# An attention and MLP block in two layers on eight cores: first weights repeated on chip, the last MLP by quarters, another pairing of heads, new tables of order

## The edit

The first self-attention weights (Aq, Ak) come once, in the first pack; two copies on VectorE and two on ScalarE repeat their columns four times, where two packs brought repeated columns before. The last MLP is split in four stages of 128 hidden columns, each with a PSUM bank of its own among the score banks, where it was two of 256. In layer L a unit holds two heads of one group, where it held one head of each of two groups, and the last half job is weighed in two pieces, one group after the other. The tables of places, warm matmuls, transfers, shifts on ScalarE and banks have new entries. In GpSimd's list the second residual of the last norm stands ahead of the inverse root.

```diff
 PACKS = {
-    "start": [("xT0", S), ("q0", P), ("k0", P), ("columns", 31)],
-    "start1": [("q1", P), ("k1", P)],
-    "start2": [("q2", P), ("k2", P), ("q3", P), ("k3", P)],
+    "start": [("xT0", S), ("Aq", D), ("Ak", D), ("columns", 31)],
     "values": [("Av", D), ("identity", P)],
     "cross": [("cT0", S), ("Ck", D), ("Cq", D), ("Cv", D)],
-    "second": [("xT1", S), ("cT1", S), ("Ak", D), ("Aq", D)],
+    "second": [("xT1", S), ("cT1", S)],
     "late": [("Lk", D), ("Lv", D), ("Ao", D), ("Co", D), ("w1", F), ("w2", F)],
     "last": [("Lq", PARTS * D), ("Lo", D), ("fc1", F), ("fc2", F)],
 }
 
-UNDER = {"start1": ("last", 0), "start2": ("last", 2 * P)}
+REPEATED_BY = {"vector": (0, 2), "scalar": (1, 3)}
 NC = F // P
 
...
 
 PLACES = {
     "tensor": {
-        -3: [("first0", "A", 0), ("qk", "A", 1), ("first1", "A", 0), ("first2", "A", 0)], -2.75: [("qk", "C", 1)],
-        -2.5: [("first3", "A", 0)], -1.75: [("v", "A", 0)], 0.5: [("qk", "C", 0)], 3.25: [("v", "C", 1)],
-        3.5: [("v", "A", 1)], 4.25: [("v", "C", 0)], 7.25: [("kT", "K", 0)], 10: [("fin", "A", 0)],
-        11: [("kT", "K", 1)], 15: [("oT", "A", 0)], 16: [("oproj", "A", 0)], 17.25: [("fin", "C", 0)],
-        18.5: [("oT", "C", 0)], 19.25: [("k", "L", 0)], 20.25: [("oproj", "C", 0)], 21.25: [("ffT", "F", 0)],
-        21.5: [("ff1_0", "F", 0)], 22: [("ff1_1", "F", 0)], 23: [("ff2", "F", 0)], 23.5: [("v", "L", 0)],
-        27: [("fin", "A", 1)], 27.25: [("qT", "Q", 0)], 28: [("q_0", "L", 0)], 29: [("q_1", "L", 0)],
-        30.5: [("oT", "A", 1)], 32.5: [("oproj", "A", 1)], 33: [("fin", "C", 1), ("oT", "C", 1)],
-        33.5: [("oproj", "C", 1), ("k", "L", 1)], 34.5: [("ffT", "F", 1)], 35: [("ff1_0", "F", 1)],
-        35.25: [("ff1_1", "F", 1)], 36.25: [("ff2", "F", 1)], 38: [("v", "L", 1)], 38.5: [("qT", "Q", 1)],
-        39.5: [("q_0", "L", 1)], 40.25: [("q_1", "L", 1)], 41: [("fin", "L", 0)], 43: [("oT", "L", 0)],
-        44.25: [("oproj", "L", 0)], 47.5: [("nT", "N", 0)], 49: [("fin", "L", 1), ("fc1_0", "N", 0)],
-        49.25: [("oT", "L", 1), ("oproj", "L", 1)], 49.5: [("fc1_1", "N", 0), ("fc2", "N", 0), ("nT", "N", 1),
-        ("fc1_0", "N", 1), ("fc1_1", "N", 1), ("fc2", "N", 1)],
+        -3: [("first0", "A", 0), ("first1", "A", 0), ("qk", "A", 1), ("first2", "A", 0)], -2.75: [("v", "A", 0)],
+        -2.5: [("qk", "C", 0), ("first3", "A", 0)], -1.5: [("v", "C", 1)], 0: [("qk", "C", 1)], 7: [("v", "A", 1)],
+        10.5: [("v", "C", 0)], 12: [("fin", "A", 0)], 13.25: [("kT", "K", 1)], 15.25: [("oT", "A", 0)],
+        16.5: [("oproj", "A", 0)], 18: [("fin", "C", 0)], 18.25: [("kT", "K", 0)], 19: [("oT", "C", 0)],
+        20: [("oproj", "C", 0)], 20.25: [("k", "L", 0)], 21.25: [("ffT", "F", 0)], 21.5: [("ff1_0", "F", 0)],
+        22: [("ff1_1", "F", 0)], 24.25: [("ff2", "F", 0)], 24.5: [("v", "L", 0)], 25.25: [("fin", "A", 1)],
+        27: [("oT", "A", 1)], 27.25: [("qT", "Q", 0)], 27.5: [("q_0", "L", 0)], 30.25: [("oproj", "A", 1)],
+        32.25: [("q_1", "L", 0)], 33: [("fin", "C", 1)], 33.25: [("oT", "C", 1), ("oproj", "C", 1)],
+        34: [("k", "L", 1)], 34.25: [("ffT", "F", 1), ("ff1_1", "F", 1), ("ff1_0", "F", 1)], 34.5: [("ff2", "F", 1)],
+        39: [("v", "L", 1)], 39.25: [("qT", "Q", 1)], 39.5: [("q_0", "L", 1)], 40.25: [("q_1", "L", 1)],
+        40.5: [("fin", "L", 0)], 41.5: [("oT", "L", 0)], 44.25: [("oproj", "L", 0)], 46.5: [("nT", "N", 0)],
+        47.5: [("fc1_2", "N", 0)], 48.25: [("fc1_0", "N", 0)], 48.5: [("fc1_1", "N", 0)], 49: [("fin", "L", 1),
+        ("fc1_3", "N", 0)], 49.25: [("oT", "L", 1), ("oproj", "L", 1), ("fc2", "N", 0), ("nT", "N", 1)],
+        49.5: [("fc1_0", "N", 1), ("fc1_1", "N", 1), ("fc1_2", "N", 1), ("fc1_3", "N", 1), ("fc2", "N", 1)],
     },
...
     "scalar": {
-        -3: [("parts0", "A", 0)], -1: [("qk", "A", 1)], 0: [("parts1", "A", 0), ("parts2", "A", 0)],
-        0.25: [("qk", "C", 1)], 0.5: [("parts3", "A", 0), ("v", "A", 0)], 1.25: [("qk", "C", 0)],
-        1.5: [("v", "C", 1)], 3.5: [("v", "A", 1)], 4.25: [("widen", "A", 1)], 4.5: [("v", "C", 0)],
...
-        49: [("oT", "L", 1), ("gelu_0", "N", 0)], 49.25: [("gelu_1", "N", 0)], 49.5: [("nT", "N", 1),
-        ("gelu_0", "N", 1), ("gelu_1", "N", 1)],
+        -3: [("parts0", "A", 0), ("parts1", "A", 0), ("qk", "A", 1), ("parts2", "A", 0)], -2: [("qk", "C", 0),
+        ("v", "A", 0)], -1: [("parts3", "A", 0)], 2.5: [("v", "C", 1)], 4.5: [("qk", "C", 1)], 7: [("v", "A", 1)],
+        10.5: [("v", "C", 0)], 12: [("widen", "A", 1)], 13: [("kT", "K", 1)], 15: [("oT", "A", 0)],
...
+        41.5: [("oT", "L", 0)], 46.25: [("nT", "N", 0)], 49: [("gelu_0", "N", 0), ("oT", "L", 1)],
+        49.25: [("gelu_2", "N", 0), ("gelu_3", "N", 0), ("gelu_1", "N", 0)], 49.5: [("nT", "N", 1),
+        ("gelu_0", "N", 1), ("gelu_1", "N", 1), ("gelu_2", "N", 1), ("gelu_3", "N", 1)],
...
     "vector": {
-        -3: [("first0", "A", 0), ("parts0", "A", 0), ("qk", "A", 1), ("first1", "A", 0), ("identity", "I", 0),
-        ("first2", "A", 0), ("parts1", "A", 0), ("stats", "K", 0), ("parts2", "A", 0)], -2: [("qk", "C", 1),
-        ("first3", "A", 0)], 1: [("parts3", "A", 0), ("qk", "C", 0)], 4: [("stats", "K", 1)], 5: [("norm", "K", 0)],
-        10: [("norm", "K", 1)], 11: [("fin", "A", 0)], 17: [("oproj", "A", 0)], 18: [("fin", "C", 0),
-        ("norm", "A", 0)], 20: [("oproj", "C", 0)], 21: [("norm", "C", 0), ("k", "L", 0)], 23: [("ff1_1", "F", 0)],
...
-        41: [("q_1", "L", 1), ("fin", "L", 0)], 45: [("oproj", "L", 0)], 46: [("norm", "N", 0), ("fin", "L", 1)],
-        49: [("oproj", "L", 1), ("norm", "N", 1), ("fc2", "N", 0), ("fc2", "N", 1)],
+        -3: [("first0", "A", 0), ("first1", "A", 0), ("parts0", "A", 0), ("parts1", "A", 0), ("identity", "I", 0),
+        ("qk", "A", 1), ("first2", "A", 0), ("parts2", "A", 0)], -2: [("qk", "C", 0)], -1: [("first3", "A", 0)],
+        1: [("parts3", "A", 0)], 5: [("stats", "K", 1)], 9: [("qk", "C", 1)], 12: [("stats", "K", 0),
+        ("norm", "K", 1)], 13: [("fin", "A", 0)], 15: [("norm", "K", 0)], 17: [("oproj", "A", 0)],
+        18: [("fin", "C", 0), ("norm", "A", 0)], 20: [("oproj", "C", 0)], 21: [("norm", "C", 0), ("k", "L", 0)],
...
+        40: [("q_0", "L", 1)], 41: [("q_1", "L", 1), ("fin", "L", 0)], 44: [("oproj", "L", 0)],
+        47: [("norm", "N", 0)], 49: [("fin", "L", 1), ("oproj", "L", 1), ("norm", "N", 1), ("fc2", "N", 0),
+        ("fc2", "N", 1)],
...
 KEEP_WARM = {
-    ("first1", "A", 0): 3, ("qT", "Q", 1): 4, ("fc1_0", "N", 1): 2, ("ffT", "F", 1): 3, ("v", "L", 1): 2,
-    ("fin", "L", 1): 2, ("qk", "C", 1): 2, ("nT", "N", 0): 1, ("fin", "C", 1): 2, ("first3", "A", 0): 2,
-    ("v", "L", 0): 1, ("qT", "Q", 0): 1, ("oT", "C", 0): 1, ("v", "C", 0): 2, ("qk", "A", 1): 1, ("oT", "C", 1): 3,
-    ("kT", "K", 1): 1, ("first0", "A", 0): 2, ("fc1_1", "N", 0): 3, ("q_1", "L", 1): 3, ("oproj", "L", 1): 2,
+    ("qT", "Q", 1): 2, ("fc1_0", "N", 1): 2, ("ffT", "F", 1): 1, ("v", "C", 0): 1, ("qk", "A", 1): 4,
+    ("first0", "A", 0): 2, ("v", "A", 1): 1, ("fc2", "N", 0): 1, ("v", "C", 1): 6, ("first2", "A", 0): 5,
+    ("oproj", "C", 0): 2, ("fin", "L", 0): 1, ("fc1_3", "N", 0): 3, ("oproj", "C", 1): 1, ("oT", "A", 1): 2,
+    ("oT", "L", 0): 1, ("k", "L", 1): 2,
 }
 
 TRANSFERS = [
-    ("pack", "start"), ("pack", "second"), ("pack", "start2"), ("pack", "start1"), ("row", "mask_A0"),
-    ("pack", "values"), ("row", "c0"), ("pack", "cross"), ("bias", "A", 0), ("bias", "A", 1), ("bias", "C", 0),
-    ("row", "c1"), ("bias", "A", 2), ("row", "mask_A1"), ("bias", "A", 3), ("bias", "C", 1), ("stack", "qk", "C", 0),
-    ("bias", "C", 2), ("stack", "qk", "A", 1), ("bias", "C", 3), ("pack", "late"), ("row", "x0"), ("row", "vectors"),
-    ("row", "x1"), ("stack", "qk", "C", 1), ("row", "mask_L1"), ("row", "mask_L0"), ("pack", "last"),
+    ("pack", "start"), ("pack", "cross"), ("pack", "second"), ("pack", "values"), ("row", "mask_A0"),
+    ("bias", "A", 0), ("row", "c1"), ("bias", "A", 3), ("bias", "A", 1), ("bias", "A", 2), ("bias", "C", 0),
+    ("bias", "C", 1), ("stack", "qk", "C", 0), ("bias", "C", 2), ("row", "c0"), ("bias", "C", 3),
+    ("stack", "qk", "A", 1), ("row", "mask_A1"), ("row", "x0"), ("pack", "late"), ("row", "vectors"),
+    ("stack", "qk", "C", 1), ("pack", "last"), ("row", "mask_L1"), ("row", "mask_L0"), ("row", "x1"),
     ("stack", "k", "L", 0), ("stack", "k", "L", 1),
 ]
 
 SHIFTED_BY_SCALAR = [
-    5, 10, 14, 15, 20, 22, 24, 26, 27, 35, 38, 40, 43, 46,
+    1, 6, 9, 21, 22, 36, 37, 43, 46,
 ]
 LEAD_A = 2
 START = UNITS * JOBS.index(("L", 1))
 
-AT_ONCE = range(2 * len(JOBS))
+LAST_HALF = 2 * len(JOBS) - 1
 FIRST_STEP, LAST_STEP = -LEAD_S, N_UNITS + 1
...
-BESIDE_HEADS, WHOLE, IN_TURN_BANKS, IN_SCORE_BANKS = 0, 1, (2, 3), (4, 5)
...
+def place(u, n):
+
+    w = u % HALF_UNITS
+    return (w % 2 * PAIR + n, w // 2) if JOBS[u // UNITS][0] == "L" else (w, n)
+
+
+def head(u, n):
+    j, at = place(u, n)
```

(102 more changed lines are left out.)

## What the kernel has to compute

```python
att = mha(x, x, x, sa_*, mask=mask1, bias=fside)            # A
out = layernorm(att + x)
att = mha(x, ctx, ctx, ca_*, bias=attn_2d_bias)             # C: its query is x as well
out = layernorm(att + out)
ff  = relu(relu(out @ w1 + b1) @ w2 + b2)                   # F
x   = layernorm(ff + out)

q = layernorm(x) @ q_w;  k, v = split(layernorm(ctx) @ kv_w)   # Q, K
att = softmax(where(mask0, -max, q @ k.T * 8 ** -0.5)) @ v     # L
x = x + att @ proj_w + proj_b
x = x + gelu(layernorm(x) @ fc1 + fc1_b) @ fc2 + fc2_b         # N
```

## Where the time went without the edit

| | before |
|---|---|
| time, median of 3 runs | 109.9 us (109.61 to 110.05) |
| the profiled execution's own time | 108.62 us |
| its span on the slowest core (core 5) | 106.8 us |
| spans of the eight cores | 101.9 to 106.8 us |
| busy: TensorE, VectorE, ScalarE, GpSimd | 90.6, 68.2, 60.6, 50.6 us |
| granted TensorE clock, slowest core | 1.000 |

### One profiled run, no edit

One profiled execution on the slowest core, in us unless ns is written; L12 is line 12 of the kernel. 1 busy time (PEld: TensorE's weight loads), 2 busy tenths in 40 slices (PEclk: granted clock), 3 DMA queues, 4 the chain that ended last, 5 costly groups with the idle time before them and its releaser, 6 DMA issues.

```text
span 106.8 us, 2735 instructions; the slowest of 8 cores (101.9 to 106.8 us)
## 1 busy us (share of the span) xinstructions
PE 90.6 (85%) x943; PEld 66.6 (62%) x943; DVE 68.2 (64%) x311; ACT 60.6 (57%) x135; POOL 50.6 (47%) x115
## 2 busy tenths in 40 slices
PE   5989798699898359998999999986999869888781
PEld 2547284486686137685898777555887557746570
DVE  2145979996946059699978959679751689503501
ACT  5034546487776068378567957354567358744650
POOL 2003032995785038936916787737440288900300
DMA  2999899358968999500340000001700000000010
GB/s 55 210 276 294 267 340 286 143 103 212 304 193 216 313 353 351 210 5 0 78 128 0 0 0 6 0 0 17 180 6 0 0 3 6 0 0 0 0 31 25
DMA packets 7037, 12.32 MB, mean 115 GB/s; under 512 B 1264, under 2 KB 5104, under 8 KB 7024
## 3 DMA queue, kind: packets, MB, share of 16 engines
q1 hardware_dynamic: 7024, 12.14, 39.8%
HBM read 8.60 MB, written 0.13 MB: 82 GB/s over the span
## 4 chain that ended last, share of the span: by engine, by line
PE 46%; DVE 18%; DMA 13%; SPq 7%; ACT 6%; issue 5%; POOL 1%; DVEq 0%
PE turn_bank L472 10%; DVE shifted L648 9%; DMA bias_c<-in_bias_cross 8%; PE head_bank L494 8%; SPq L408 6%; DMA pack_second<-in_pack_second 5%; PE score_bank L453 4%; PE stage_bank L544 3%; PE stage_bank L529 2%; PE stage_bank L591 2%; PE head_bank L591 2%; PE stage_bank L512 2%; ACT probsT L812 2%; PE stage_bank L506 2%; PE head_bank L544 1%
## 5 line engine op out<-in xcount | busy, mean ns | idle before, releaser
L812 ACT ACTIVATE probsT<-turn_bank 128x512 f32<-128x512 f32 x48 | 28.1, 596 | 12.4 <-PE turn_bank L472 12.2
L472 PE MATMUL turn_bank<-pack_values,shifted 128*128 128x128 f32 x192 | 28.0, 277 | 1.6 <-POOL shifted L930 0.9
L472 PEld LDWEIGHTS turn_bank<-pack_values,shifted 128*128 128x128 f32 x192 | 21.2, 141 | 5.1 <-POOL shifted L930 2.5
L930 POOL TENSOR_SCALAR shifted<-shifted,neg_max_A 128x256 f32<-128x256 f32 x29 | 14.1, 499 | 9.3 <-DVE neg_max_A L648 9.3
L930 POOL TENSOR_SCALAR shifted<-shifted,neg_max_L 128x256 f32<-128x256 f32 x27 | 12.6, 479 | 7.7 <-DVE neg_max_L L648 7.7
L648 DVE CUSTOM_DVE_ANT_0 shifted<-score_bank,bias_c 128x256 f32<-128x256 f32 x32 | 11.8, 418 | 6.0 <-DMA bias_c<-in_bias_cross 3.5
L930 POOL TENSOR_SCALAR shifted<-shifted,neg_max_C 128x256 f32<-128x256 f32 x26 | 12.1, 479 | 7.3 <-DVE neg_max_C L648 7.3
L648 DVE CUSTOM_DVE_ANT_0 shifted<-score_bank,mask_L 128x256 f32<-128x256 f32 x32 | 11.6, 419 | 3.2 <-PE score_bank L453 3.2
L648 DVE CUSTOM_DVE_ANT_0 shifted<-score_bank,bias_a 128x256 f32<-128x256 f32 x32 | 11.7, 420 | 2.1 <-PE score_bank L453 2.0
L439 PE MATMUL score_bank<-mask_A,identity 128*128 128x512 bf16 x16 | 5.0, 384 | 3.9 <-DVE neg_max_C L648 2.8
L830 ACT ACTIVATE headsT<-head_bank 128x256 f32<-128x256 f32 x12 | 4.6, 386 | 4.2 <-PE head_bank L494 4.0
(11 more groups left out here) (215 smaller groups left out, 174.1 us busy)
## 6 DMA issues: line engine op xcount, KB each, us to landing
bias_a<-in_bias_self SPq DMA_DIRECT2D x4, 512.0 KB, 10.5
bias_c<-in_bias_cross SPq DMA_DIRECT2D x4, 512.0 KB, 9.5
stacks_C<-qk_parts_C SPq DMA_DIRECT2D x8, 192.0 KB, 5.9
stacks_A<-qk_parts_A SPq DMA_DIRECT2D x8, 128.0 KB, 2.7
pack_last<-in_pack_last SPq DMA_DIRECT2D x1, 832.0 KB, 6.4
stacks_A<-qk_parts_A SPq DMA_DIRECT2D x4, 192.0 KB, 5.3
pack_late<-in_pack_late SPq DMA_DIRECT2D x1, 768.0 KB, 10.5
vectors<-in_vectors SPq DMA_DIRECT2D x1, 704.0 KB, 11.0
```

The source lines that it names most:

```text
L472: last = pe.transpose(out[:, at:at + P], shifted[:, u % N_SHIFTED, n, kt * P:(kt + 1) * P], identity)
L812: act.activation(probsT[:, half % N_PROBS, j, :, :, :].rearrange("p n t q -> p (n t q)"), turn_bank[u % T_BANKS][:], ACT.Exp).then_inc(exp ...
L930: pool.tensor_scalar(at, at, -1.0, neg_max[jobs[i]][:, h:h + 1], ALU.mult, ALU.add)\
```

## A guess before measuring

The prediction saw reachable time in the cross bias wait and the end, with TensorE limiting after that wait. Gains of 2.7 + 0.3 + 0.5 + 0.25 + 0.4 us, summed as 4.3 us, gave 105.6 us, between 103.2 and 108.5 us.

## On the chip

The edit saved 5.9% of the run time.

| | before | changed |
|---|---|---|
| time, median | 109.98 us (109.61 to 110.2, 5 runs) | 102.81 us (102.51 to 104.33, 5 runs) |
| ratio, 95% interval | 1 | 0.941 (0.936 to 0.946) |
| spans of the eight cores, profiled execution | 101.9 to 106.8 us | 99.4 to 102.5 us |
| granted TensorE clock by core | 0.984 to 1.000 | 0.983 to 1.000 |

The profiled execution of the changed kernel is the longest of its five (104.33 us), with two cores behind the rest.

A forecast was written before the change was run, and what follows sets the result against it.

The forecast's parts named there:

- the wait for the cross bias: VectorE's 3.5 us wait before the middle: last bias piece four to six us sooner, some 2.7 us back.
- The 512 KB fewer: Transfers at the start: loading 512 KB less, counted among the reasons the last bias piece lands sooner; no separate size.
- the start: Before the first projection: about 0.4 us given up for a copy, second group no longer waits for a transfer; 0.3 us gained.
- The end: Last weighing, gelu table load and last MLP: terms of 0.5, 0.25 and about 0.4 us gained.
- half of the last weighing: At the end: half of the last 1.06 us of weighing moves ahead of the last exponentials, 0.5 us gained.
- the gelu table's load: At the end: the 1.28 us load moves into ScalarE's wait for the last attention, freeing about 0.25 us.
- the quarters: Last MLP: first gelu and last product each need one matmul instead of two, about 0.4 us gained.
- The middle: TensorE-bound middle: 8 filling matmuls fewer, worth under a microsecond if the clock holds; counted as little.
- The rival that the clock halves there: Middle: fewer filling matmuls halve the granted clock for some seven us of work, ending near 112 us; slower given 0.10.

## Afterwards

### Why the prediction was right in its cause and too small in its size

- **Main cause of the outcome: the order of two projections, and with it the time at which the transfer list may go on.** SyncE issues in order, and before the change it issued nothing from 10.4 us until the query and key parts of job C0 were ready at 21.2 us on the slowest core. With C0's parts made ahead of C1's, and nothing else, the kernel before took 105.13 us, a ratio of 0.961; with C1's parts put ahead again in the changed kernel it took 107.04 us, a ratio of 0.978 where the change has 0.941. So some 4.2 of the 6.5 us (0.039 and 0.037 of 109.9 us) come from this, shown from both sides. The prediction named this place first: C0's parts earlier, the last piece of the cross bias landing four to six us sooner, VectorE's wait for it mostly gone. The piece landed 7 us sooner (27.0 for 34.1 us, medians of the eight cores).

- **Its size was the step that failed.** The prediction took the wait for the cross bias, 3.5 us on the slowest core, and gave 2.7 us of it back. It treated the delay as one wait of one core in one execution. The whole 3.5 us came back: from unit 4 to unit 16 the slowest core had needed 17.8 us, and with C0's parts first every core needed 14.3 us; the eight spans, 101.9 to 106.8 us with waits of 0.5 to 3.5 us, came to 101.6 to 103.5 us. And the wait was priced in one mild execution (108.62 us, where the median is 109.98 us), in which the slowest core kept a granted TensorE clock of 1.000. In 26 of the 27 executions of the kernel before that the other ratios rest on, the slowest core had a mean granted clock of 0.953 to 0.984; with C0's parts first this was so in one execution of four (0.980), and with C1's first again in all four (0.968 to 0.984). What that costs shows in the kernel with its first weights loaded once, where the same wait is left: one core waited 3.8 us for the bias, TensorE stood idle for 2.76 us of it, its granted clock fell to 0.50 (1.2 of 2.4 GHz) and stayed there to 44 us, and the core took 20.8 us from unit 4 to unit 16, 6.5 us more than without a wait. So the term is worth the longest wait among eight cores and the clock lost behind it. How much of the 4.2 us is the clock was not measured apart, and a wait does not always bring it: the core that waited 3.5 us kept 1.000.

- **The 512 KB fewer** were counted by the prediction as a reason for earlier landing. Alone they gave nothing: with the weights loaded once and repeated on chip the kernel took 110.82 us (ratio 1.011, interval 0.995 to 1.028), and the last bias piece was issued at 28.64 us where it had been 28.66 us. Nor is the 0.3 us seen that it gave to the start, for a second group that no longer waits for a transfer: the first exponential of the changed kernel begins later (17.4 us against 15.7 us, medians of the cores), and a lead appears only by unit 4 (21.6 against 23.6 us).

- **The end**, forecast at 1.15 us: 0.5 us for half of the last weighing, 0.25 us for the gelu table's load, 0.4 us for the quarters. Behind the last exponential the changed kernel is 0.9 us shorter (12.2 for 13.1 us), close to the sum. But the new end alone in the kernel before took 110.39 us, no gain: the stretch ahead of that exponential grew by 0.8 us. The failed step is that half of the weighing "moves ahead of the last exponentials" and is saved: it moved onto TensorE (0.62 us), right ahead of the transposes that feed the last exponential, where TensorE was the limit. In the changed kernel the stretch from unit 16 to the last exponential grew by 0.4 us (51.5 for 51.1 us), so 0.5 us net is left. The gelu table load did go into a wait: on core 0 the copy of the heads ends at 88.99 us, the load runs from 89.01 to 90.29 us, and the last attention's copy starts at 90.82 us. The Trainium skill, "ScalarE: Activation LUTs", section "What ACT_TABLE_LOAD costs", states 1283 ns for the load, which the 1.28 us of the trace bears out, and some 1380 ns of drain besides; here the load begins 0.02 us after the copy of the heads and the gelu 0.01 us after the load, at 90.30 us, so no such drain shows in this trace.

- **The middle**, forecast at little: from unit 16 to unit 40 both kernels need 43.6 us on core 0 (38.6 to 82.2 and 35.8 to 79.4 us). The rival that the clock halves there, with fewer filling matmuls, came in small part: the mean granted clock was 1.000 on six of eight cores and 0.983 on two, and on one of these the clock was at 0.50 from 66 to 68 us and unit 16 to the last exponential took 53.5 us, where core 0 took 51.5 us. The prediction priced half clock by four matmuls that took 1.65 us at the start and 0.82 us later; the granted clock reads 1.00 in both places, so those two rows do not show that price. Rows at 0.50 do: four transposes took 1.06 us on that core, 0.60 us on core 0 at 1.00.

- **The number.** The forecast was 105.6 us, between 103.2 and 108.5 us. 102.81 us lies 0.4 us under the range's lower end; by the ratio, 0.941 of 109.9 us is 103.4 us, just inside it.

- **What stays open: some 2.2 us**, the step from 0.961 to 0.941. In the traces 0.5 us of it is the end, and the rest lies ahead of unit 4, where the changed kernel is another 1.9 us ahead (21.6 against 23.5 us, medians); from unit 4 to unit 16 both need about the same (14.4 and 14.3 us). The prediction had no term for this but the 0.3 us at the start. Three single moves were tried. C1's parts put back ahead of unit 4, to step 1, in the changed kernel cost nothing measurable (ratio 0.940), though unit 16 came 0.5 us later. The value projections of A1 and C0 moved later, on top of C0's parts first, gave 0.978 with a new wait of 1.79 us for a PSUM bank, and 0.963 without it. Loading the weights once alone gave nothing, though it was not tried together with C0's parts first. Also not tried by themselves: the new list of subtractions on ScalarE, the later norm statistics of the context on VectorE, and the new order of transfers. That the rest needs several entries of the tables at once is argued and not shown.

### What to carry to other kernels

Look for the stretch in which the queue that issues transfers stands still, and ask which single result it stands for: making that result first was worth more here than 512 KB fewer ahead of the standstill, and it took the exchange of two entries in three tables. When eight cores are timed by the slowest, read the same wait on all eight, in more than one execution, and the granted clock behind it, before pricing it. Work taken from behind the last step of a chain has to land where its engine idles; here it landed ahead of that step on the limiting engine and cost about what it saved.

### What the runs showed of the hardware

One program waits very differently for the same transfers on the eight cores of one execution: VectorE's wait for the cross bias was 0.2 to 5.4 us with the weights loaded once, 0 to 5.4 us with the new end, 0.5 to 3.5 us before. Which cores wait is not fixed: mainly 1, 3, 5 and 6 before, 2, 4, 6 and 7 with the last bias piece issued first. How much the cores disturb each other's transfers was not tried.

A wait can be followed by a slower clock. On one core of the kernel with its weights loaded once TensorE stood idle from 35.0 to 37.8 us; its granted clock fell from 1.00 to 0.50 in that time and rose again at 44 us, with the engine busy nearly throughout from 38 us on. The core lost 6.5 us for a wait of 3.8 us. In the kernel before, a core with a wait of 3.5 us stayed at 1.00.

TensorE went through its list strictly in order: with the value projections moved later, the next entry waited 1.79 us for a bank that VectorE had not read, and the transposes of the units behind it stood as well. The Trainium skill, "PSUM — Partial Sum Buffer", section "Engine vs sequencer instructions", says that matmuls start and complete in program order; the trace agrees with this number.
